# Fourth powers taken apart on ACT, and two products of each batch moved from DVE to ACT and POOL

### What does this kernel compute?

```python
diff = q[:, :, :, None, :] - k[:, :, None, :, :]      # 256 x 256 x 16 for each head
s = where(near0, R, sin(R * safe) / safe)
score = prod(s, axis=-1)                              # product over the 16 channels
a4 = score ** 4
attn = a4 / (sum(a4, axis=-1, keepdims=True) + EPS)
out = einsum('bhqk,bhkd->bhqd', attn, v)
```

### What does the change do?

Before, POOL makes the ratio's fit in two products (`line` times `num_f`, then times `bowl`), from two ACT functions of the denominators for `bowl` and one for `line`, and ACT squares the result twice. After, ACT makes the inverse fourth power of the denominators in three functions (Square, Arctan, Identity) and the fourth power of the numerators in two Squares, and one POOL product of the two writes the weights. That product stands behind the numerators' first fold in POOL's order, where the two products before stood ahead of it.

In heads 2 and 4 of each batch of eight, for the second unit of the head, DVE no longer multiplies `nC`. ACT copies the chunk from PSUM to a new tile `last`, and POOL multiplies it into the numerators.

```diff
+SHARED = (2, 4)
+        def shared(u):
+            return u % 2 == 1 and u // 2 % H in SHARED
...
             def score(i):
-                pool.wait_ge(line_made, i + 1)
-                pool.wait_ge(num_f_done, i + 1)
-                nc.gpsimd.tensor_tensor(line, num_f, line, ALU.mult).then_inc(num_line_done, 1)
-                pool.wait_ge(num_line_done, i + 1)
-                pool.wait_ge(bowl_made, 2 * i + 2)
-                nc.gpsimd.tensor_tensor(bowl, line, bowl, ALU.mult).then_inc(ratio_ready, 1)
+                pool.wait_ge(inv4_step, 3 * i + 3)
+                pool.wait_ge(num4_step, 2 * i + 2)
+                wait(pool, av_done, 2 * i - 2)
+                nc.gpsimd.tensor_tensor(weight4[i % 2][:, :, :], num4, inv4, ALU.mult).then_inc(w4_ready, 1)
...
             def quotient(i):
...
                 fold(den8, den[j], 2 * L).then_inc(den8_done, 1)
+                pool.wait_ge(taken["nC"], by_dve(2 * i + 2))
+                wait(pool, num_f_done, i)
+                if shared(2 * i + 1):
+                    n = i // H * len(SHARED) + SHARED.index(i % H)
+                    pool.wait_ge(taken["nB"], 2 * i + 2)
+                    pool.wait_ge(last_copied, n + 1)
+                    nc.gpsimd.tensor_tensor(num[j][:, 1, :], num[j][:, 1, :], last[:, :], ALU.mult).then_inc(last_done, 1)
+                    pool.wait_ge(last_done, n + 1)
+                fold(num8, num[j], 2 * L).then_inc(num8_done, 1)
                 if i:
                     score(i - 1)
-                pool.wait_ge(taken["nC"], 2 * i + 2)
-                wait(pool, num_f_done, i)
-                fold(num8, num[j], 2 * L).then_inc(num8_done, 1)
...
+            def copy_last(u):
+                act.wait_ge(filled["nC"], u + 1)
+                wait(act, last_done, u // 2 // H * len(SHARED) + SHARED.index(u // 2 % H))
+                nc.scalar.copy(last[:, :], pair[PAIR["nC"]][:, :]).then_inc(last_copied, 1)
...
-            def make_bowl(i, part):
...
-            def make_line(i):
...
-            def first_square(i):
...
-            def second_square(i):
...
+            def invert(i, step):
+                if step == 0:
+                    act.wait_ge(den_f_done, i + 1)
+                    wait(act, w4_ready, i)
+                    nc.scalar.activation(inv4, den_f, ACT.Square, bias=fit_col[:, 0:1]).then_inc(inv4_step, 1)
+                elif step == 1:
+                    act.wait_ge(inv4_step, 3 * i + 1)
+                    nc.scalar.activation(inv4, inv4, ACT.Arctan, bias=fit_col[:, 1:2], scale=SLOPE).then_inc(inv4_step, 1)
                 else:
...
+                    act.wait_ge(inv4_step, 3 * i + 2)
+                    nc.scalar.activation(inv4, inv4, ACT.Identity, bias=fit_col[:, 2:3]).then_inc(inv4_step, 1)
+
+            def power_num(i, step):
+                if step == 0:
+                    act.wait_ge(num_f_done, i + 1)
+                    wait(act, w4_ready, i)
+                    nc.scalar.activation(num4, num_f, ACT.Square).then_inc(num4_step, 1)
+                else:
+                    act.wait_ge(num4_step, 2 * i + 1)
+                    nc.scalar.activation(num4, num4, ACT.Square, scale=r_pow[:, 4:5]).then_inc(num4_step, 1)
...
             # ACT, slot(u)
                 if odd and 0 <= u - 3 < 2 * NHEAD:
-                    make_line((u - 3) // 2)
-                    make_bowl((u - 3) // 2, 0)
+                    for step in range(3):
+                        invert((u - 3) // 2, step)
...
                 if nxt:
                     first_den(u + 1)
                 if odd:
+                    if 0 <= u < NUNIT and shared(u):
+                        copy_last(u)
                     if 0 <= u - 3 < 2 * NHEAD:
-                        make_bowl((u - 3) // 2, 1)
+                        for step in range(2):
+                            power_num((u - 3) // 2, step)
                     side(u, 2)
-                if even and 0 <= u - 4 < 2 * NHEAD:
-                    first_square((u - 4) // 2)
-                    second_square((u - 4) // 2)
...
             # DVE, slot(u)
-                if this:
+                if this and not shared(u):
                     times_num(u, "nC", taken["nB"])
...
             # PE, slot(u)
-                    fill(u + 1, "nB", taken["nC"], u + 1)
+                    wait(pe, last_copied, by_pool(u + 1))
+                    fill(u + 1, "nB", taken["nC"], by_dve(u + 1))
```

More of the change, by code:

```diff
@@ L45 @@
 NEAR_RECIP = float(0x7EB50000)
-LINE, BOWL, FLOOR, GAIN = 1.0305907726287842, -0.5152953863143921, 0.2652903199195862, 14.196002006530762
+MIDDLE, SLOPE, SHIFT, LEVEL, GAIN = -0.814098596572876, 11.079343795776367, -2.322369337081909, 1.2343480587005615, 6.795773983001709
 ATTN_EPS = 1e-6
@@ L111, in build @@
         r_col = sb("r_col", [P, 1])
-        r_pow = sb("r_pow", [P, 4])
+        r_pow = sb("r_pow", [P, 5])
         h = sb("h", [P, NT, C])
@@ L151, in build @@
         recip_col = sb("recip_col", [P, 1])
+        last = sb("last", [P, CHUNK])
         head = sb("head", [P, 4, 2, L])
-        num_f, den_f, line, bowl = (head[:, i] for i in range(4))
-        cubic_col = sb("cubic_col", [P, 3])
-        score2 = sb("score2", [P, 2, L])
+        num_f, den_f, inv4, num4 = (head[:, i] for i in range(4))
+        fit_col = sb("fit_col", [P, 3])
         weight4 = [sb(f"weight4_{i}", [P, 2, L]) for i in range(2)]
@@ L218, in build @@
         taken = {c: sem("taken_" + c) for c in CHUNKS[2:]}
+        last_copied = sem("last_copied"); last_done = sem("last_done")
         den8_done = sem("den8_done"); num8_done = sem("num8_done"); scale_done = sem("scale_done")
         den_scaled = sem("den_scaled"); num_scaled = sem("num_scaled"); den_f_done = sem("den_f_done")
-        bowl_made = sem("bowl_made"); line_made = sem("line_made"); num_line_done = sem("num_line_done")
+        inv4_step = sem("inv4_step"); num4_step = sem("num4_step")
         num_f_done = sem("num_f_done")
-        ratio_ready = sem("ratio_ready"); sq_done = sem("sq_done"); w4_ready = sem("w4_ready")
+        w4_ready = sem("w4_ready")
         av_done = sem("av_done"); av_copied = sem("av_copied")
@@ L238, in build, with by_dve, by_pool @@
         e_done = sem("e_done"); y_added = sem("y_added"); out_done = sem("out_done"); wp_zero = sem("wp_zero")
+        def shared(u):
+            return u % 2 == 1 and u // 2 % H in SHARED
+        def by_dve(n):
+            return sum(not shared(u) for u in range(n))
+        def by_pool(n):
+            return n - by_dve(n)
         def wait(eng, s, value):
@@ L401, in _ @@
             nc.gpsimd.memset(recip_col[:, :], -NEAR_RECIP).then_inc(consts_set, 1)
-            nc.gpsimd.memset(cubic_col[:, 0:1], LINE).then_inc(consts_set, 1)
-            nc.gpsimd.memset(cubic_col[:, 1:2], BOWL).then_inc(consts_set, 1)
-            nc.gpsimd.memset(cubic_col[:, 2:3], FLOOR).then_inc(consts_set, 1)
+            nc.gpsimd.memset(fit_col[:, 0:1], MIDDLE).then_inc(consts_set, 1)
+            nc.gpsimd.memset(fit_col[:, 1:2], SHIFT).then_inc(consts_set, 1)
+            nc.gpsimd.memset(fit_col[:, 2:3], LEVEL).then_inc(consts_set, 1)
             for j in range(NOP):
@@ L541, in _ @@
             act.wait_ge(consts_set, 10)
-            act.wait_ge(s_rpow, 4)
+            act.wait_ge(s_rpow, 5)
             def two(a):
@@ L763, in near_reciprocal @@
                                      bias=recip_col[:, 0:1]).then_inc(scale_done, 1)
-            def make_bowl(i, part):
-                if part == 0:
+            def invert(i, step):
+                if step == 0:
                     act.wait_ge(den_f_done, i + 1)
-                    wait(act, sq_done, i)
-                    nc.scalar.activation(bowl, den_f, ACT.Square, bias=cubic_col[:, 1:2]).then_inc(bowl_made, 1)
-                else:
-                    act.wait_ge(bowl_made, 2 * i + 1)
-                    nc.scalar.activation(bowl, bowl, ACT.Identity, bias=cubic_col[:, 2:3]).then_inc(bowl_made, 1)
-            def make_line(i):
-                act.wait_ge(den_f_done, i + 1)
-                wait(act, ratio_ready, i)
-                nc.scalar.activation(line, den_f, ACT.Identity, bias=cubic_col[:, 0:1], scale=-1.0).then_inc(line_made, 1)
-            def first_square(i):
-                act.wait_ge(ratio_ready, i + 1)
-                wait(act, w4_ready, i)
-                nc.scalar.activation(score2[:, :, :], bowl, ACT.Square, scale=r_pow[:, 3:4]).then_inc(sq_done, 1)
-            def second_square(i):
-                act.wait_ge(sq_done, i + 1)
-                wait(act, av_done, 2 * i - 2)
-                nc.scalar.activation(weight4[i % 2][:, :, :], score2[:, :, :], ACT.Square).then_inc(w4_ready, 1)
+                    wait(act, w4_ready, i)
[3 more added lines that the diff above has]
+                    nc.scalar.activation(inv4, inv4, ACT.Arctan, bias=fit_col[:, 1:2], scale=SLOPE).then_inc(inv4_step, 1)
+                else:
+                    act.wait_ge(inv4_step, 3 * i + 2)
```

(7 more changed lines are left out.)

### What does the profiler show before the change?

How to read it: one execution, slowest core, us unless ns; L and a number is a source line. 1 busy time by engine, 2 the same in 40 slices (tenths; PEclk the granted TensorE clock), 3 DMA queues, 4 the chain that set the end, 5 groups by cost and what they waited for, 6 DMA issues and landing times.

```text
span 1375.4 us, 17452 instructions
## 1 busy us (share of the span) xinstructions
PE 1080.5 (79%) x4820; PEld 522.7 (38%) x4820; DVE 1109.4 (81%) x1440; ACT 804.0 (58%) x1481; POOL 1081.3 (79%) x858
## 2 busy tenths in 40 slices
PE   3567877778778777777787787767787999999998
PEld 2112322233233223322332232223333666666676
DVE  1599899989989998999899999999896565664343
ACT  2266567656666665667566667656655665653333
POOL 3299999999999999999999999999999655541000
PEclk9999999999999999999999999999999999999999
DMA  3321101110020011001100210110000000000000
GB/s 102 92 74 57 38 18 30 46 30 24 24 60 24 15 58 34 24 21 48 28 26 23 58 27 15 42 45 25 15 0 3 1 1 3 1 1 1 9 8 16
DMA packets 56165, 40.17 MB, mean 29 GB/s; under 512 B 10116, under 2 KB 47598, under 8 KB 56070
## 3 DMA queue, kind: packets, MB, share of 16 engines
q1 hardware_dynamic: 55464, 38.76, 10.1%
q10 hardware_dynamic: 606, 0.31, 0.1%
HBM read 22.26 MB, written 16.78 MB: 28 GB/s over the span
## 4 chain that ended last, share of the span: by engine, by line
PE 46%; issue 15%; DVE 15%; ACT 13%; POOL 9%; SPq 1%; DMA 0%; DVEq 0%; ACTq 0%; POOLq 0%
PE pair L1463 14%; DVE num L1085 6%; PE pair L1475 6%; DVE den L1092 6%; ACT den L748 5%; PE pair L1624 4%; PE pair L1612 4%; ACT num L755 3%; PE pair L1437 2%; PE pair L1302 2%; POOL eight L491 2%; PE pair L1559 2%; PE pair L1532 2%; PE pair L1518 2%; POOL head L464 1%
## 5 line engine op out<-in xcount | busy, mean ns | idle before, releaser
L1463 PE MATMUL pair<-q_op,k_op 25*128 25x512 bf16 (+1 forms) x2048 | 543.3, 605 | 237.5 <-DVE den L1092 84.7
L1092 DVE SCALAR_TENSOR_TENSOR den<-pair,den 128x1024 f32<-128x1024 f32 x384 | 468.5, 1220 | 56.4 <-ACT den L748 26.6
L1085 DVE SCALAR_TENSOR_TENSOR num<-pair,num 128x1024 f32<-128x1024 f32 x384 | 457.7, 1211 | 15.6 <-PE pair L1463 15.6
L1463 PEld LDWEIGHTS pair<-q_op,k_op 25*128 25x128 bf16 (+1 forms) x2048 | 100.5, 101 | 569.7 <-DVE num L1085 178.7
L755 ACT ACTIVATE num<-pair 128x1024 f32<-128x1024 f32 x128 | 130.9, 1023 | 177.5 <-PE pair L1463 177.5
L748 ACT ACTIVATE den<-pair 128x1024 f32<-128x1024 f32 x128 | 130.8, 1022 | 166.8 <-PE pair L1463 166.6
L464 POOL TENSOR_TENSOR head<-eight 128x512 f32<-128x512 f32 x128 | 162.8, 1272 | 10.0
L464 POOL TENSOR_TENSOR eight<-den 128x1024 f32<-128x1024 f32 x64 | 150.8, 2356 | 12.3 <-DVE den L1092 11.8
L1475 PEld LDWEIGHTS pair<-v_ext,weight 128*128 128x128 f32 x512 | 118.3, 320 | 89.6 <-issue 89.4
L491 POOL TENSOR_TENSOR eight<-eight 128x1024 f32<-128x1024 f32 x64 | 151.0, 2359 | 1.2 <-ACT eight L762 1.2
L464 POOL TENSOR_TENSOR eight<-num 128x1024 f32<-128x1024 f32 x64 | 150.9, 2357 | 0.0
(11 more groups left out here) (211 smaller groups left out, 1477.6 us busy)
## 6 DMA issues: line engine op xcount, KB each, us to landing
k_op<-k_trig SPq DMA_DIRECT2D x128, 48.0 KB
q_op<-q_trig SPq DMA_DIRECT2D x256, 24.0 KB
q_trig<-piece SPq DMA_DIRECT2D x24, 128.0 KB, 1.9
k_trig<-piece SPq DMA_DIRECT2D x24, 128.0 KB, 1.9
k_op<-k_pieces SPq DMA_DIRECT2D x126, 12.0 KB
q_op<-q_pieces SPq DMA_DIRECT2D x126, 12.0 KB
q_pieces<-piece SPq DMA_DIRECT2D x24, 64.0 KB, 1.7
k_pieces<-piece SPq DMA_DIRECT2D x24, 64.0 KB, 1.7
```

Source lines behind the costliest of these rows:

```text
L1085: nc.vector.scalar_tensor_tensor(n, pair[PAIR[c]][:, :], 1.0, n, ALU.mult, ALU.mult).then_inc(taken[c], 1)
L1092: nc.vector.scalar_tensor_tensor(d, pair[PAIR[c]][:, :], 1.0, d, ALU.mult, ALU.mult).then_inc(taken[c], 1)
L1463: mm = nc.tensor.matmul(a[:, t * 512:(t + 1) * 512], k_op[j][r:r + ROWS[s], lane, par * P:(par + 1) * P], q_op[j][r:r + ROWS[s], :, lane, ...
```

### What were the times without the change?

| | before |
|---|---|
| median of 3 runs | 1378.16 us (1377.23 to 1381.76) |
| profiled execution, its own time | 1377.2 us |
| span of that execution's trace | 1375.4 us |
| DVE busy | 1109.4 us, 81% |
| POOL busy | 1081.3 us, 79% |
| PE busy | 1080.5 us, 79% |
| ACT busy | 804.0 us, 58% |
| granted PE clock | 1.0 |

### What was predicted before the run?

POOL and DVE, both nearly full, were taken to bound layer 0's Fourier attention, with DVE the fuller afterwards. About 4 us less a batch, some 33 us over eight, minus 4 us for waits, gave 1349 us, range 1332 to 1367.

### Did it help?

Run time went up by 1.2%.

The changed kernel takes 1396.20 us (median of 4 runs, 1394.32 to 1396.53) against 1378.63 us before: a ratio of 1.0122, 95% interval 1.0108 to 1.0135. It is 17.6 us slower.

The account below looks back on a forecast made before the run.

Parts of the forecast that it names:

- POOL and DVE were the full engines: Layer 0's Fourier attention: POOL busy 191.5 and DVE 190.0 to 190.2 of 200 us, so a gain needs both to lose work.
- ACT keeps five 128x512 functions a head: ACT in layer 0's Fourier attention: the number of 128x512 functions per head stays five, so no time was added for them.
- from idle time: ACT's 16 added copies, about 1.02 us each and 16 us in all, were to fit where ACT is idle.
- The 4 us taken off for two waits: Gain cut by 4 us: DVE waiting for ACT's first denominators (24.7 of 51.9 us), POOL's scaling 1.3 us closer to the fold.
- The table loads of Arctan: Rival: two 1.28 us loads a head on ACT, about half of 164 us showing, some 1425 us; slower at all: 0.08.
- The shared products as a gain for DVE: In two heads of eight DVE loses one product of 1.21 us: 2.4 us a batch, 19 us in all.
- Dividing the sum by a share of 96.5%: DVE's 117.5 us a batch, at 96.5% busy, makes a batch about 122 us, 4 us less, some 33 us over eight.

### Why was the prediction wrong?

The prediction was 1349 us, from 1332 to 1367; the kernel takes 1396.2 us, 17.6 us more than before instead of 30 less. The main cause: with one POOL product of 1.27 us a head left out and ACT left as it was, the kernel took 1351.3 us, 28 less; ACT's functions in their new places and the table loads for Arctan gave all of it back, 32 us (1383.4 us), because DVE, by then the fullest engine, waits for ACT: 15.7 us between 100 and 1000 us without them, 38.6 us with them. The shared products (the two of each batch that went from DVE to ACT and POOL) then added 13 us.

From run to run, each differing from the one above by the part named (the wait is DVE's idle time until ACT between 100 and 1000 us, a stretch of some 56 to 59 of the 64 heads):

| kernel | us | step | DVE's wait for ACT |
|---|---|---|---|
| before | 1378.6 | | 25.9 |
| one POOL product of 1.27 us a head left out, ACT as before | 1351.3 | -28 | 15.8 |
| the same with POOL's new order | 1352.7 | +1 | 15.7 |
| fourth powers with four ACT functions, no Arctan table | 1364.5 | +12 | 24.3 |
| the third function ahead of the denominators' copy put back | 1375.3 | +11 | 34.1 |
| Arctan and its tables put back: the fourth powers alone | 1383.4 | +8 | 38.6 |
| the shared products put back: the changed kernel | 1396.2 | +13 | 61.9 |

- **POOL and DVE were the full engines: right.** With one POOL product of 1.27 us a head left out and nothing else changed, the kernel fell by 28 us. That is a third of the 81 us that POOL lost; behind POOL stands the loop of PE's fills, ACT's first copies and DVE's products, at nearly the same pace: DVE is then busy for 191 of 200 us.
- **"ACT keeps five 128x512 functions a head", so that nothing is charged for their new places, and 16 copies "from idle time": the step that failed.** The count was right and so was ACT's share (60%, 58 before). But ACT works in a fixed order, one slot for each unit, and the five functions moved. Before, two stood ahead of a denominators' copy, one behind it and two in the next slot; after, three stand ahead and two behind, all in the same slot. Where ACT also does work for neighbouring batches there, the next copy or piece comes later, and DVE waits for it. With one 0.72 us function of that slot left out the kernel took 1364.5 us instead of 1375.3, 11 us less; with the three moved behind the copy, all five in a row, it took 44 us more than the fourth powers alone, partly because POOL then waits 36.0 us for their results. ACT's idle time lies ahead of its copies, where it waits for chunks (254 of 900 us); it had room for that one function in six of the eight steps of a batch, and none in the other two, which each grew by 0.76 us. The +12 is the one step of the table that changes several things at once: four functions in one slot against five spread ones, and the weights written by POOL. DVE's wait for ACT rises by 8.6 us in it, as its whole idle time does (45.5 to 54.1 us of 900), which fits the same cause; spreading the functions was not tried.
- **The 4 us taken off for two waits: far too small.** The prediction named both, DVE's for ACT's first denominators and POOL's for the reciprocal. DVE's wait for that copy rose from 24.7 to 38.8 us and for ACT as a whole from 25.9 to 61.9 us. POOL's for the reciprocal rose as well, to 28.6 us, but such a wait need not cost time: in the kernel with one POOL product left out, POOL's new order alone raised it from 9.0 to 26.4 us and the time by 1.4 us, within the runs' spread.
- **The table loads of Arctan: the rival was real, its size was not.** The prediction feared two loads a head, 164 us. It was six loads, each at the first Arctan after a batch's Exp, and three more at the end, where Arctan and the softmax's Exp take turns, 9 in all, 11.5 us of ACT; with Abs in Arctan's place, which needs none of them, the fourth powers alone became 8 us faster and the changed kernel 10. The Trainium skill ("ScalarE: Activation LUTs", section "What ACT_TABLE_LOAD costs") gives 1283 ns for the load and about 1380 ns of drain beside it. The trace agrees on the load, 1283 ns each time; no such drain shows: in the kernel with the functions moved behind the copy, a Square that starts at 607.08 and takes 0.71 us is followed by the load at 607.81 and the Arctan at 609.10.
- **The shared products as a gain for DVE: wrong.** The prediction added up DVE's 19 us as if DVE would be the fuller engine. With the shared products alone, in the kernel before, the time rose by 28 us: POOL was the fuller engine there, and DVE's 19 us did not make up for POOL's 38. With the fourth powers alone DVE is indeed the fuller one (186 of 200 us, POOL 175), yet the shared products cost 13 us on top: DVE's wait for ACT rises by 23 us, from 38.6 to 61.9, against the 17 us of products (14 of 1.21 us) that it lost in that stretch. One of them was put into head 4, whose step on POOL also holds a layer's scale and a third piece, so that it went from 18.4 to 21.1 us. With head 6 in its place the kernel takes 1388.2 us, 8 us less, though a middle batch wins only 0.4 us, and the second and the last 1.5 and 2.2. The remaining 5 us were not taken apart; a candidate is the copy, 1.0 us more of ACT in the slot that holds all five functions, for which POOL waited 10.5 us of 900.
- **Dividing the sum by a share of 96.5%: wrong.** The prediction took a batch as DVE's work over the share that DVE would be busy. A batch took 129.6 us, not 122, with DVE at 88 to 90% and POOL at 90%. The share was nearly within reach: with the POOL product left out alone DVE was busy for 191 of 200 us, 95.5%. With ACT's new order DVE spends 62 of 900 us waiting for ACT; the share before was not a property of DVE that carries over.

### What carries over to other kernels?

Before moving work to an engine with idle time, look in its timeline for what it waits for, and between which two instructions the new work will stand; an engine that is 60% busy can lack room at the one place in its order that others wait for. When the fullest engine loses work, ask what stands right behind it, and measure that by leaving the work out and changing nothing else. Work for an engine with a fixed order goes into the steps in which that engine has least to do; spreading it over the slots is the next thing to try here, and no run has done it.

### What did the runs show that was not expected?

- After an Exp, the load ahead of the next Arctan does not serve the Sin that follows in the same batch: Sin loads a table again (5 loads of 1283 ns before and after). After that load Arctan needs none. So the table with both is not the one that is loaded for Arctan.
- An ACT function with a column of SBUF as bias or scale takes 0.71 to 0.72 us on 128x512 and the one without (the numerators' first Square) 0.63. The Trainium skill ("ScalarE: Activation LUTs", section "What ACT_TABLE_LOAD costs") puts each such operand at about 93 ns, and the trace agrees.
- POOL's wait for ACT's reciprocal rose from 9.0 to 26.4 us when POOL's order alone was changed, and the time by 1.4 us, within the runs' spread (1351.2 to 1353.0 against 1351.2 to 1354.6). It took the place of a wait of 26.0 us for another of ACT's functions, which fell to nothing. A new wait in the list is not yet a cost.
